# Group norm and linear attention over 8 images: two sweeps per image recast as one stream that projects one image while it mixes the last

### Which function is being tuned?

```python
y = (x - mean_g) / sqrt(var_g + 1e-5)                 # 32 groups of 8 channels, over all tokens
q, k, v = split(y @ w_qkv.T + b_qkv)                  # per head 3 x 16
k, v = layernorm(k), layernorm(v)                     # over the 16 channels of a head, std with ddof=1
kv = einsum('bnhd,bnhe->bhde', k, v) / n
out = x + einsum('bnhd,bhde->bnhe', q, kv)
```

### What was edited?

The 512 steps of all images form one stream, written out without loops. Step s projects 256 tokens of an image and, 69 steps behind, mixes one unit (512 tokens by 128 channels, half of the channels) of what came before, so that 443 steps do both. The fp16 pairs of y made for the projection are kept in a ring of 72 steps and are not made again. x is therefore read twice: once in chunks for the statistics, once in units to be normalised. The residual is no longer rebuilt and added by VectorE: x = mean + std y is put on the diagonal of M (with a common scale for each row), and ScalarE carries the sum out of PSUM with one activation. There are three buffers of kv, x units, x chunks and outputs, and one of squares; scaling v covers 16 elements of a head instead of 15, and its reciprocals are one instruction fewer. The unread matmuls are gone.

The diff, cut to its core:

```diff
-SLOTS = ISLOTS + 3
-BLOCK = 2048
-STEPS = BLOCK // (TILE * GT)
-FIRST = 3
-LEAD = 4
-IDLE = (9, 7, 3, 10)
+STEP = TILE * GT
+UNIT = 2 * STEP
+ISTEPS = N // STEP
+STEPS = B * ISTEPS
+LAG = 5
+SHIFT = ISTEPS + LAG
+ACC = 3
+RING = 72
+KVS = 3
+XAS = 3
+XSS = 3
+OUTS = 3
...
-        ring = sb("ring", [P, SLOTS, HALVES, SLOT], fp32)
-        y_hi = sb("y_hi", [P, QUARTERS, HALVES, QTOK], fp16)
-        y_lo = sb("y_lo", [P, QUARTERS, HALVES, QTOK], fp16)
-        kv = sb("kv", [P, 4, GT, 2 * HEADS, D], fp32)
-        scratch = sb("scratch", [P, 2, SLOT], fp32)
+        ring = sb("ring", [P, RING, 2, HALVES, STEP], fp16)
+        xa = sb("xa", [P, XAS, HALVES, UNIT], fp32)
+        xs = sb("xs", [P, XSS, UNIT], fp32)
+        o_sb = sb("o_sb", [P, OUTS, UNIT], fp32)
+        kv = sb("kv", [P, KVS, GT, 2 * HEADS, D], fp32)
+        sq = sb("sq", [P, GT * KV], fp32)
+        m_hi = sb("m_hi", [P, 2, 2, HALVES, P], fp16)
...
+            def load_unit(v):
+                if v - XAS >= IUNITS:
+                    sp.wait_ge(split_ready, 2 * (v - XAS) + 2)
+                b, u = v // IUNITS, v % IUNITS
+                sp.dma_start(xa[:, v % XAS, :, :], x_v[b, :, :, u * UNIT:(u + 1) * UNIT])\
+                  .then_inc(xa_in[v % XAS], 16)
...
+            def load_chunk(b, c):
+                n = (b - 1) * 2 * IUNITS + c
+                if n >= XSS:
+                    sp.wait_ge(stats_done, 2 * IUNITS + n - XSS + 1)
+                sp.dma_start(xs[:, n % XSS, :], x_v[b, :, c % 2, c // 2 * UNIT:(c // 2 + 1) * UNIT])\
+                  .then_inc(xs_in[n % XSS], 16)
...
+            def store(k):
+                b, u, half = k // ISTEPS, k % ISTEPS // 2, k % 2
+                sp.wait_ge(evacuated, k + 1)
+                sp.dma_start(out_v[b, :, half, u * UNIT:(u + 1) * UNIT], o_sb[:, k % OUTS, :])\
+                  .then_inc(stored[k % OUTS], 16)
...
+            for s in range(STEPS + SHIFT):
+                v = (s + 6) // 2
+                if s % 2 == 0 and IUNITS <= v < B * IUNITS:
+                    load_unit(v)
+                b, j = (s + 2) // ISTEPS, (s + 2) % ISTEPS
+                if b + 1 < B:
+                    for c in chunks(j):
+                        if b > 0 or c >= XSS:
+                            load_chunk(b + 1, c)
+                if s >= SHIFT:
+                    store(s - SHIFT)
...
+            def low(s):
+                pool.wait_ge(hi_ready, s + 1)
+                nc.gpsimd.tensor_tensor(y_lo(s), step_x(s), y_hi(s), ALU.subtract).then_inc(split_ready, 1)
...
+            def scale_v(s):
+                pool.wait_ge(inv_ready, s + 1)
+                i = s % KVS
+                v = kv[:, i, :, HEADS:, :]
+                nc.gpsimd.tensor_tensor(v, v, inv_kv[:, i, :, :, None].to_broadcast([P, GT, HEADS, D]),
+                                        ALU.mult).then_inc(v_scaled, 1)
...
+            for w in range(STEPS + 1):
+                if w >= 1:
+                    sigmas(w - 1)
+                if w + 2 < STEPS:
+                    low(w + 2)
+                if w >= 1:
+                    scale_v(w - 1)
...
+            def normalise(v, a):
+                b = v // IUNITS
+                if v % IUNITS == 0 and a == 0:
+                    act.wait_ge(scale_ready, b + 1)
+                if v >= IUNITS:
+                    act.wait_ge(xa_in[v % XAS], 16 * loads_of(v))
+                t = unit_x(v)[:, a, :]
+                nc.scalar.activation(t, t, ACT.Identity, scale=y_scale[:, b % 2, a:a + 1],
+                                     bias=y_shift[:, b % 2, a:a + 1]).then_inc(normed, 1)
...
+            def high(s):
+                act.wait_ge(normed, 2 * (s // 2) + 2)
+                if FREE <= s < RING:
+                    act.wait_ge(split_ready, s - FREE + 4)
+                if s >= RING:
+                    act.wait_ge(mixed, (s - RING) // 2 * 2 + 2)
+                nc.scalar.activation(y_hi(s), step_x(s), ACT.Copy).then_inc(hi_ready, 1)
...
+            def squares(s):
+                act.wait_ge(biased, s + 1)
+                if s >= 1:
+                    act.wait_ge(summed, s)
+                nc.scalar.activation(sq[:, :].rearrange("p (t h j) -> p t h j", t=GT, j=J),
+                                     kv[:, s % KVS, :, :, 0:J], ACT.Square).then_inc(squared, 1)
...
+            def evacuate(k):
+                b, half = k // ISTEPS, k % 2
+                if k % ISTEPS == 0:
+                    act.wait_ge(shift_ready, b + 1)
+                if k >= OUTS:
+                    act.wait_ge(stored[k % OUTS], 16 * (k // OUTS))
+                act.wait_ge(mixed, k + 1)
+                nc.scalar.activation(o_sb[:, k % OUTS, :], blend[:, half, :], ACT.Identity,
+                                     scale=out_scale[:, b % 2, half:half + 1],
+                                     bias=shift[:, b % 2, half:half + 1]).then_inc(evacuated, 1)
...
+            for w in range(STEPS + SHIFT - 1):
+                b, j = w // ISTEPS, w % ISTEPS
+                v, a = ((w + 5) // 2, 0) if w % 2 else ((w + 4) // 2, 1)
+                if v < B * IUNITS:
+                    normalise(v, a)
+                if w < STEPS:
+                    squares(w)
+                if w + 1 >= SHIFT:
+                    evacuate(w + 1 - SHIFT)
+                if w + 3 < STEPS:
+                    high(w + 3)
+                if j == MEAN and b + 1 < B:
                     group_std(b + 1)
+                if j == 1 and 1 <= b <= B:
+                    copy_u(b - 1)
+                if w < STEPS:
+                    roots(w)
...
+            def fold_rows(b):
+                i = b % 2
+                own(dve.scalar_tensor_tensor(total[:, i, :], x_scale[:, i, :], Y_SCALE, row_scale[:, :],
+                                             ALU.mult, ALU.add))
+                own(dve.reciprocal(inv_total[:, :], total[:, i, :]))
+                own(dve.tensor_scalar(out_scale[:, i, :], total[:, i, :], 1.0 / (M_SCALE * Y_SCALE), None, ALU.mult))
+                own(dve.scalar_tensor_tensor(f_row[:, :], row_scale[:, :], float(N), inv_total[:, :],
+                                             ALU.mult, ALU.mult))
+                own(dve.scalar_tensor_tensor(d_row[:, :], x_scale[:, i, :], Y_SCALE, inv_total[:, :],
+                                             ALU.mult, ALU.mult))
+                if b >= 1:
+                    dve.wait_ge(shift_prod, b)
+                dve.tensor_scalar(s_mat[:, 0, :], ident[:, :], f_row[:, 0:1], None, ALU.mult)
+                dve.tensor_scalar(s_mat[:, 1, :], ident[:, :], f_row[:, 1:2], None, ALU.mult).then_inc(fold_ready, 1)
...
+            def fold(b):
+                dve.wait_ge(fold_prod, b + 1)
+                dve.tensor_tensor(l_sc[:, :, :], l_mat[:, :, :],
+                                  small[:, 0:2 * P].rearrange("p (g c) -> p g c", g=2), ALU.mult)
+                dve.tensor_scalar(d_mat[:, 0, :], ident[:, :], d_row[:, 0:1], None, ALU.mult)
+                dve.tensor_scalar(d_mat[:, 1, :], ident[:, :], d_row[:, 1:2], None, ALU.mult).then_inc(folded, 1)
...
+            def add_bias(s):
+                if s >= KVS:
+                    dve.wait_ge(kv_done, s - KVS + 1)
+                dve.wait_ge(projected, s + 1)
                 dve.tensor_tensor(
+                    kv[:, s % KVS, :, :, 0:J],
+                    prod[:, 2 * (s % 2):2 * (s % 2) + 2, 0:KV].rearrange("p t (h j) -> p t h j", j=J),
                     bias[:, :].rearrange("p (h j) -> p h j", j=J)[:, None, :, :].to_broadcast([P, GT, 2 * HEADS, J]),
                     ALU.add).then_inc(biased, 1)
...
+            def sum_squares(s):
+                dve.wait_ge(squared, s + 1)
+                dve.tensor_reduce(sigma[:, s % KVS, :, :],
+                                  sq[:, :].rearrange("p (t h j) -> p t h j", t=GT, j=J),
+                                  AX.X, ALU.add).then_inc(summed, 1)
...
+            for w in range(STEPS + 4):
+                b, j = w // ISTEPS, w % ISTEPS
+                if w < STEPS:
+                    add_bias(w)
+                if 1 <= w <= STEPS:
+                    invert(w - 1)
+                if j == 1 and b >= 1:
+                    read_sums(b - 1)
+                if b + 1 < B:
+                    for c in chunks(j):
+                        chunk_stats(b + 1, c)
+                    if AGGR <= j < AGGR + HALVES:
+                        channel_stats(b + 1, j - AGGR)
+                    if j == MEAN - 1:
+                        group_mean(b + 1)
+                    if j == MEAN + 1:
+                        group_scale(b + 1)
+                if j == FOLD and b < B:
+                    fold_rows(b)
+                if j == FOLD + 2 and b < B:
+                    fold(b)
+                if w < STEPS:
+                    sum_squares(w)
+                if j == 2 and b >= 1:
+                    split_m(b - 1)
+                if j == 3 and b >= 1:
+                    out_shift(b - 1)
...
```

(245 more changed lines are left out.)

515 lines of the change are left out of this document (78 added, 437 removed).

### Where does the old version spend its time?

One profiled execution on the slowest core, in us unless ns is written; L12 is line 12 of the kernel. 1 busy time (PEld: TensorE's weight loads), 2 busy tenths in 40 slices (PEclk: granted clock), 3 DMA queues, 4 the chain that ended last, 5 costly groups with the idle time before them and its releaser, 6 DMA issues.

```text
span 2476.4 us, 75627 instructions
## 1 busy us (share of the span) xinstructions
PE 2284.2 (92%) x26050; PEld 1095.7 (44%) x26050; DVE 2117.0 (85%) x3086; ACT 1790.5 (72%) x2540; POOL 1945.2 (79%) x2287
## 2 busy tenths in 40 slices
PE   2699999999999999999999999999999999999999
PEld 1344444444444444444444444444444444444444
DVE  7788898888988889888898888888898888988864
ACT  0577686776777766777767767677686776868867
POOL 0588787887688876888768887688786887878876
PEclk9999999999999999999999999999999999999999
DMA  9000192003910058000670008500094001910015
GB/s 344 2 0 0 54 404 88 0 0 119 383 44 0 0 194 350 1 0 1 256 288 1 0 1 324 220 1 0 1 374 171 0 0 35 404 55 0 0 69 204
DMA packets 76329, 271.72 MB, mean 110 GB/s; under 512 B 9376, under 2 KB 10656, under 8 KB 76192
## 3 DMA queue, kind: packets, MB, share of 16 engines
q1 hardware_dynamic: 73472, 268.47, 27.8%
q10 hardware_dynamic: 2720, 1.38, 0.3%
HBM read 135.60 MB, written 134.22 MB: 109 GB/s over the span
## 4 chain that ended last, share of the span: by engine, by line
PE 43%; POOL 30%; issue 14%; DVE 7%; POOLq 2%; ACT 2%; ACTq 1%; DVEq 0%; DMA 0%
POOL kv L371 13%; POOL y_lo L357 10%; PE prod L941 8%; PE prod L942 8%; PE prod L943 8%; PE prod L884 6%; PE prod L886 5%; PE prod L885 5%; POOL kv L378 4%; PE acc L855 3%; DVE stats L567 2%; POOL sig_kv L382 2%; ACT y_hi L465 1%; POOLq L357 1%; DVE ring L668 1%
## 5 line engine op out<-in xcount | busy, mean ns | idle before, releaser
L691 DVE TENSOR_TENSOR kv<-prod,bias 128x960 f32<-128x960 f32 x512 | 591.9, 1156 | 207.3 <-PE prod L886 193.7
L884 PE MATMUL prod<-w_hi,y_hi 128*128 128x480 f16 x2016 | 743.8, 369 | 16.5 <-issue 12.1
L357 POOL TENSOR_TENSOR y_lo<-ring,y_hi 128x512 f16<-128x512 f16 (+1 forms) x512 | 597.1, 1168 | 188.1 <-ACT y_hi L465 124.1
L886 PE MATMUL prod<-w_hi,y_lo 128*128 128x480 f16 x2016 | 738.8, 366 | 0.0
L885 PE MATMUL prod<-w_lo,y_hi 128*128 128x480 f16 x2016 | 738.7, 366 | 0.0
L482 ACT ACTIVATE scratch<-kv 128x960 f32<-128x960 f32 x512 | 510.4, 997 | 215.4 <-DVE kv L691 215.3
L364 POOL TENSOR_TENSOR y_lo<-ring,y_hi 128x1024 f16<-128x1024 f16 (+1 forms) x256 | 545.2, 2150 | 136.6 <-ACT y_hi L476 134.6
L682 DVE TENSOR_REDUCE sigma<-scratch 128x64 f32<-128x960 f32 x512 | 560.7, 1096 | 0.0
L371 POOL TENSOR_TENSOR kv<-kv,inv_kv 128x480 f32<-128x480 f32 x504 | 507.7, 1007 | 39.1 <-DVE inv_kv L701 30.1
L941 PE MATMUL prod<-y_hi,m_hi 128*128 128x512 f16 x1024 | 388.2, 379 | 4.0 <-DVE m_lo L765 1.9
L943 PE MATMUL prod<-y_hi,m_lo 128*128 128x512 f16 x1024 | 388.1, 379 | 0.0
(11 more groups left out here) (102 smaller groups left out, 1707.7 us busy)
## 6 DMA issues: line engine op xcount, KB each, us to landing
ring<-in_x SPq DMA_DIRECT2D x224, 512.0 KB, 5.3
out<-kv SPq DMA_DIRECT2D x224, 512.0 KB, 6.0
ring<-in_x SPq DMA_DIRECT2D x16, 1024.0 KB, 18.8
out<-ring SPq DMA_DIRECT2D x32, 512.0 KB, 3.9
ring<-in_L_conv_w_qkv ACTq DMA_DIRECT2D x1, 768.0 KB, 6.2
ring<-in_tables ACTq DMA_DIRECT2D x1, 190.0 KB, 3.1
tab<-in_tables ACTq DMA_DIRECT2D x1, 128.0 KB, 2.1
ring<-in_L_conv_vln_w ACTq DMA_DIRECT2D x1, 128.0 KB, 5.8
```

The costliest lines, as they stand in the source:

```text
L357: nc.gpsimd.tensor_tensor(staged(y_lo, j), step_of(b, k, j), staged(y_hi, j), ALU.subtract).then_inc(split_ready, 1)
L691: dve.tensor_tensor(kv[:, j % 4, :, :, 0:J], prod[:, 2 * (j % 2):2 * (j % 2) + 2, 0:KV].rearrange("p t (h j) -> p t h j", j=J), bias[:, :] ...
L884: pe.matmul(o, hi, w_hi[:, a, :], start=a == 0, stop=False)
L886: ins = pe.matmul(o, lo, w_hi[:, a, :], start=False, stop=a == HALVES - 1)
```

### How fast was the old version?

| what | value |
|---|---|
| median of 3 runs | 2478.01 us |
| profiled execution, its own time | 2478.36 us |
| span of the trace | 2476.4 us |
| TensorE (PE) busy | 2284.2 us, 92% |
| VectorE (DVE) busy | 2117.0 us, 85% |
| GpSimd (POOL) busy | 1945.2 us, 79% |
| ScalarE (ACT) busy | 1790.5 us, 72% |
| DMA | 271.72 MB, mean 110 GB/s |

### What happened to the run time?

The edit saved 5.7% of the run time.

The changed kernel takes 2336.62 us (median of 4 runs, 2335.46 to 2338.43), against 2478.34 us before: a ratio of 0.943, 95% interval 0.9414 to 0.9447. The forecast of 2340 us was met within 0.2%. The two traces show where the time went.

What follows compares the result with a forecast made beforehand. TensorE's 4.20 us was taken to bound the mixed steps, VectorE's 3.4 us the first 69. Terms 84 + 235 + 1861 + 40 + 97 make 2317 us; with 1% added, 2340 us, range 2285 to 2430.

Steps and rivals of the forecast that it cites:

- The central step of the forecast: In mixed steps, TensorE's step becomes 2.92 + 1.28 = 4.20 us, and the other engines fit under it.
- the gaps and idling matmuls between the sweeps: Between the two sweeps of an image: these would be lost, about 20 us an image.
- start, until projections run: Start of the kernel: 84 us to the first full step, as before the change.
- 69 steps that only project: First steps, nothing to mix: VectorE's round sets them, 69 x 3.4 = 235 us.
- 443 mixed steps: Steps that project and mix: TensorE sets them, 443 x 4.2 = 1861 us.
- small matrices between images: Between images: small matrices, overlapped, cost 8 x 5 = 40 us.
- 69 mixings at the end: End of the kernel: 69 groups of six matmuls alone, held a little by stores, 69 x 1.4 = 97 us.
- 1% for VectorE being late: Added to the sum of 2317 us for steps where statistics and the folding of rows make VectorE late.
- The allowance of 3.4 us a step: First 69 steps: VectorE's bias add, ScalarE's squares and VectorE's reduction, 1.156 + 0.996 + 1.095 plus handovers, some 3.4 us.
- The forecast's strongest case for another outcome: Every step: four engines, three DMA streams and unlooped code make it 4.6 us, about 2500 us total; slower was given 0.07.

### Why was the prediction right?

**What makes the kernel faster is the order: one mixing in each projection step.** With the same work, but the 64 mixings of an image done in one run, the kernel takes 2569.6 us; one mixing in each step takes 2336.6 us. That is 233 us for overlap. A step without mixing mostly lasts 3.28 to 3.30 us, because VectorE's bias add (1.16 us), ScalarE's squares (1.01 us) and VectorE's reduction (1.15 us) follow each other; TensorE needs only 2.92 us of it. A mixing step lasts 4.22 us, which is TensorE's 2.92 + 1.29, and the round of the others disappears under it. For 1891 us TensorE has no gap.

The central step of the forecast was that sum, 4.2 us from 2.92 us of projection and accumulation and 1.28 us of mixing, on the ground that no other engine needs more than 3.4 us. It measured 4.22. With a third of each mixing left out, the step fell to 3.79 us and the kernel to 2131.1 us, so nothing else was close to the limit. The granted TensorE clock was 1.00 in the 1891 us with mixings, its upper level of 2.4 GHz, and a matmul of 512 columns starts every 0.216 us there. The Trainium skill, TensorE: Matmul & The Clock Gate, "Phases on the wall clock" under "Step-by-step: what each phase is for", gives 512 columns at 2.4 GHz plus about 2.5 ns, measured there as 215.7 ns. The trace agrees.

Against the kernel before, the gain adds up from TensorE's side. Its matmuls need 512 x 4.22 = 2161 us. From the first projection (74.9 us) to the end the kernel before took 2401.5 us, so 241 us more than that. The changed kernel takes 2232.8 us from its first projection (102.7 us), 72 us more: about 39 us in the 69 steps that VectorE sets, 22 us of small matrices and 12 us in the mixings at the end. That is 169 us gained, and the later first projection takes 28 us back (26 of them for the wait told below), which leaves the 141 us between the two traces. The forecast said that the gaps and idling matmuls between the sweeps, about 20 us an image, would go; in the image of 298.0 us before, 64 steps of about 3.06 us and 64 mixings of 1.29 us leave 19 to 20 us for passing from one sweep to the other, and 9 us more are the waits in the steps (3.06 instead of 2.92 us).

In those passages the kernel before also lost some of its TensorE clock. In the 6 us before this stretch TensorE had waited twice (0.49 and 0.69 us), with unread matmuls between, and in it waits 2.14 us once more, until 288.10 (stretch, its length, busy us and instructions of PE, PEld, DVE, ACT and POOL, granted clock, DMA share, GB/s):

```profile
286.00:290.00 4.00, 1.90 (x36) 1.28 (x37) 2.44 (x3) 0.00 (x0) 4.00 (x2) 0.73 0.02 4
```

The granted clock was 0.73, so it was at the lower level, 1.2 GHz, for part of these 4 us. Over the whole run it was 0.994, which is worth some 15 us at most (an estimate, 0.006 x 2476 us), and the changed kernel shows 1.00. So a small part of the gain can be clock. Of the 233 us of the order it is 5 us at most, for with the mixings in one run the clock was 0.998.

Term by term, forecast and then measured:

| term | forecast us | measured us |
|---|---|---|
| start, until projections run | 84 | 102.7 |
| 69 steps that only project | 235 | 240.3 |
| 443 mixed steps | 1861 | 1869.5 (443 x 4.22) |
| small matrices between images | 40 | 21.8 (the rest of 1891.3) |
| 69 mixings at the end | 97 | 101.2 |
| sum | 2317 | 2335.5 |
| 1% for VectorE being late | 23 | nothing in the mixed steps |

The forecast added the 1% for steps in which statistics and folded rows make VectorE late. In the 443 mixed steps that did not happen: there VectorE waits for TensorE 346.5 us. It happened where nothing is mixed: the 69 steps took 3.48 us on average, against 3.29 us for a plain one, with 3.64 us where two chunks of statistics fall and 4.5 to 5.2 us in five steps with folded rows or small matrices. The allowance of 3.4 us a step had nearly covered that.

In the place of the 1% stood a cost that the forecast didn't have. It took the start "as now", and the start is 26 us longer: the wait that held back the load of x until the parameters had landed is gone from the code, x fills the DMA engines first, and the parameters of 0.5 KB land after 19 us instead of 5. With that one wait put back the kernel took 2310.7 us and its first projection moved from 102.7 to 76.4 us. (The 84 us of the forecast run to the first full step, some 10 us after the first projection at 74.9 us before, so without this fault the start would have been priced too high, if anything.) The step of 4.22 us was understood; that the total came within 0.2% is partly luck, since the unneeded 23 us and the 18 us too many for small matrices made up for the start, 19 us too low, and for smaller shortfalls in the three kinds of steps, 18 us together.

The Trainium skill, DMA: Bandwidth & Descriptors, "Queues, rings and completion order", says that each DMA engine goes round between the rows that have work, a packet at a time. By that a small transfer on ScalarE's queue should be slowed by x on the other queue but pass most of it. The runs show only the delay, and cannot tell how it is shared between descriptors written late (one issue took 7.89 us instead of 0.56) and data waiting.

The forecast's strongest case for another outcome, a step of 4.6 us from four engines and three streams at once and from code without loops, did not come about. Bias add and reduction kept their durations within 0.06 us, DMA moved 176 GB/s in the mixed stretch where 409 had been reached in a stretch of the second sweep before, and ScalarE waited 16.7 us in 1891 for its x.

The rest of the change, seen without the order, is a loss. At 2569.6 us the kernel with its mixings in one run is 90.6 us slower than the kernel before (2479.1 us in the same comparison), though it makes the pairs of y only once and drops the residual on VectorE and the unread matmuls. Its step lasts 3.28 us where the step before lasted about 3.06, and 26 us of the 91 are the start. Two differences bear on the step: there is one buffer of squares now instead of two, and the next image's statistics lie in the round of VectorE instead of in the second sweep. Neither was tried alone, so how the loss is shared between them is open.

### What carries over to other kernels?

When two sweeps have different limits, price a merged step as the sum of the busiest engine's work and check that every other engine's round, dependences included, is shorter; if so, the merged time is that sum, and the rounds and waits of the other engines are free: here 4.22 us against a sum of 4.21. Work saved on engines that will wait anyway brought nothing by itself (91 us slower without the order); its use is to let the sweeps fit together, here in memory and under TensorE's step. The steps before and after the overlap, 69 at either end, keep their own limits and have to be priced by themselves. In a rewrite, go through the waits that vanish as well as through those that are new; the one at the very start cost 26 us, more than any term of the stream was off by.

### What did the runs show of the hardware?

Transfers of 0.5 KB, issued 13 to 17 us after the start while loads of 1 MB from another engine's queue were under way, landed after 19 us, against 5 us without that stream, and the issuing instruction itself was held for up to 7.89 us where it otherwise takes 0.45 to 0.56 us.

Over 1891 us TensorE ran without a recorded gap at a granted clock of 1.00. The first projections of the changed kernel, behind 37.8 us in which TensorE had no work and a few small matmuls, started 0.40 us apart (480 columns) from 102.74 to 107.92 us and 0.20 us apart after that. The granted clock reads 1.00 in this stretch too, so at the start of the work the spacing of the matmuls says more than that column.
